# Preparing the batches of a pipelined attention stage step by step instead of all ahead of it

## The edit

Only batch 0 is normalised, transposed and turned into latents ahead of step -3 (for batch 1 the row statistics too). The same work for batches 1, 2 and 3 stands inside steps -3, -2 and -1 of every engine, between the work of the pairs. The fold of the output weights is made in two halves, in steps -1 and 0. The high and low parts of the pairs' weights are made one pair a step, in steps -2 to 3. The loads of rows, pairs and rotation tables are cut into pieces and issued in another order, some from within the steps; the loads for the later sublayers, which had begun in step 0, begin in step 4. The preparation uses PSUM banks 6 and 7, where it had used 2 to 6.

```diff
-        xt_ps, latT_ps, fold_ps = bank[2], bank[3], bank[4:6]
+        xt_ps, lat_ps, latT_ps, fold_ps = bank[6], bank[7], bank[6], bank[7]
...
+            def load_rows(c):
+                at = slice(NT * c, NT * (c + 1))
+                sp.dma_start(x_sb[:, at], x_view[:, at]).then_inc(x_in[c], 16)
+            def load_pairs(first, last):
+                for i in range(2):
+                    sp.dma_start(wqk_raw[:, first:last, i * P:(i + 1) * P],
+                                 wqk_view[:, first:last, 2 * i * P:(2 * i + 1) * P]).then_inc(wqk_in[last - 2], 16)
+            def load_rope(i):
+                for u in range(2):
+                    for f in range(2):
+                        sp.dma_start(rope[bass.ds(HD * u + f, HD // 2, step=2), 2 * i:2 * i + 2],
+                                     t["rope"][HD * u + HD // 2 * f:HD * u + HD // 2 * (f + 1), 2 * i:2 * i + 2]
+                                     ).then_inc(rope_in[i], 16)
+            load_rows(0)
             sp.dma_start(ident[:], t["ident"]).then_inc(ident_in, 16)
             sp.dma_start(wkd[:], t["wkd"]).then_inc(wkd_in, 16)
-            wqk_view = t["wqk"].rearrange("h p n -> p h n")
-            def load_pairs(first, last, done):
-                for i in range(2):
-                    sp.dma_start(wqk_raw[:, first:last, i * P:(i + 1) * P],
-                                 wqk_view[:, first:last, 2 * i * P:(2 * i + 1) * P]).then_inc(done, 16)
-            load_pairs(0, 2, wqk0_in)
-            sp.dma_start(x_sb[:, NT:], x_view[:, NT:]).then_inc(x_in, 16)
+            load_pairs(0, 2)
+            load_rope(0)
+            load_rope(1)
+            load_rows(1)
             sp.dma_start(mask[:], t["mask"]).then_inc(mask_in, 16)
-            sp.dma_start(wvu[:], t["wvu"]).then_inc(wv_in, 16)
-            sp.dma_start(wot[:], t["wot"]).then_inc(wv_in, 16)
-            for u in range(2):
-                for f in range(2):
-                    sp.dma_start(rope[bass.ds(HD * u + f, HD // 2, step=2)],
-                                 t["rope"][HD * u + HD // 2 * f:HD * u + HD // 2 * (f + 1)]).then_inc(rope_in, 16)
-            load_pairs(2, PAIRS, wqk_in)
             def swap_lanes(m, i):
...
                     swap_lanes(m, 0)
                     swap_lanes(m, 1)
-            for at in range(-FRONT, 0):
+            for at in range(-FRONT, 4):
                 step(Step(at))
-            sp.wait_ge(wqk_hi, 3)
-            sp.wait_ge(wqk_lo, PAIRS // 2)
-            sp.wait_ge(wqk_lo2, 1)
+                if at == -3:
+                    load_rows(2)
+                    load_pairs(2, 3)
+                elif at == -2:
+                    load_rows(3)
+                    load_pairs(3, 4)
+                    sp.dma_start(wvu[:], t["wvu"]).then_inc(wv_in, 16)
+                    sp.dma_start(wot[:], t["wot"]).then_inc(wv_in, 16)
+                elif at < 3:
+                    load_pairs(at + 5, at + 6)
+            sp.wait_ge(wqk_hi, PAIRS - 1)
+            sp.wait_ge(wqk_lo, PAIRS)
             sp.wait_ge(late_set, 5)
-            sp.wait_ge(wout_ps, NT)
+            sp.wait_ge(wout_ps, 2)
             sp.wait_ge(lat_ps_done, B)
-            at = 0
+            at = 4
...
-            for c in range(B):
-                inv_std(c + 1, ln1_vareps[:, c], ln1_rstd[:, c])
-                if c == 1:
-                    weights_low(0)
-                    weights_low(1)
+            inv_std(1, ln1_vareps[:, 0], ln1_rstd[:, 0])
+            weights_low(0)
+            inv_std(2, ln1_vareps[:, 1], ln1_rstd[:, 1])
+            weights_low(1)
...
+                if m.at in (-3, -2):
+                    c = m.at + 5
+                    inv_std(c + 1, ln1_vareps[:, c], ln1_rstd[:, c])
+                if -2 <= m.at <= 3:
...
                 row_stats(n, lambda i: x_sb[:, NT * b + i])
             def ln1_stats(c):
+                dve.wait_ge(x_in[c], 16)
...
             def rotate(m, ahead, i):
                 ps = ring_ps[ring_bank(m, 3 * i)]
+                if m.at == -FRONT:
+                    dve.wait_ge(rope_in[i], 64)
...
                     rotate(m, 3, 0)
                 if m.exists(1):
                     row_recip(m, 1, 3)
+                if m.at == -2:
+                    latent_low(1)
+                elif m.at == -1:
+                    latent_low(2)
+                    ln1_centred(3)
                 if m.exists(2):
                     row_max(m, 2, 0)
                 if m.exists(3):
                     rotate(m, 3, 1)
+                if m.at == -3:
+                    ln1_centred(1)
+                    ln1_stats(2)
+                    xt_low(1)
+                elif m.at == -2:
+                    ln1_centred(2)
+                elif m.at == -1:
+                    xt_low(3)
                 if m.exists(2):
                     row_max(m, 2, 1)
+                    if m.at == -2:
+                        xt_low(2)
+                        ln1_stats(3)
                     row_recip(m, 2, 0)
+                if m.at == -1:
+                    latent_low(3)
...
-            dve.wait_ge(x0_in, 16)
             ln1_stats(0)
             ln1_centred(0)
             dve.wait_ge(wkd_in, 16)
             V.tensor_copy(wkd_hi[:], wkd[:])
             dve.drain()
             V.tensor_tensor(wkd_lo[:], wkd[:], wkd_hi[:].bitcast(F32), ALU.subtract).then_inc(wkd_split, 1)
-            xt_low(0)
-            dve.wait_ge(x_in, 16)
-            ln1_stats(1)
-            ln1_centred(1)
-            latent_low(0)
-            ln1_stats(2)
-            xt_low(1)
...
             V.tensor_copy(identb[:], ident[:])
+            xt_low(0)
+            ln1_stats(1)
+            latent_low(0)
             dve.wait_ge(mask_in, 16)
             V.tensor_copy(maskb[:], mask[:]).then_inc(consts, 1)
-            dve.wait_ge(rope_in, 64)
...
-            dve.wait_ge(u_out, U_BASE)
...
+            def latents(c):
+                act.wait_ge(lat_ps_done, c + 1)
+                A.copy(lat_full[:], lat_ps[:])
+                A.copy(lat2[:, c * S:(c + 1) * S], lat_ps[:]).then_inc(lat_hi_done, 1)
+            def latents_by_token(c):
+                act.wait_ge(latT_done, c + 1)
+                A.copy(lat_tok[:, c].rearrange("p (i l) -> p i l", l=LAT),
+                       latT_ps.rearrange("p (i l) -> p i l", l=2 * LAT)[:, :, 0:LAT]).then_inc(u_out, 1)
+            def output_weights(half):
+                act.wait_ge(wout_ps, half + 1)
+                A.copy(w_out[:, 4 * half:4 * half + 4].rearrange("p h d -> p (h d)"), fold_ps[:]).then_inc(wout_done, 1)
             def step(m):
+                if m.at == -3:
+                    latents_by_token(0)
+                    xt_high(1)
+                elif m.at == -2:
+                    latents(1)
+                if m.at == 0:
+                    output_weights(1)
                 if m.exists(1):
                     exponent(m, 1, 2)
                     exponent(m, 1, 3)
+                if m.at == -1:
+                    latents_by_token(2)
+                    xt_high(3)
+                if m.exists(1):
                     pt_copy(m, 1, 0)
                     pt_copy(m, 1, 1)
                 if m.exists(2):
                     exponent(m, 2, 0)
+                    if m.at == -2:
+                        latents_by_token(1)
+                        xt_high(2)
                     exponent(m, 2, 1)
+                if m.at == -2:
+                    latents(2)
+                elif m.at == -1:
+                    latents(3)
                 if m.exists(0):
                     m.wait(act, pv_done, 1, 0, 1)
                     A.copy(u_sb[:], u_ps).then_inc(u_out, 1)
                 if m.exists(1):
                     pt_copy(m, 1, 2)
                     pt_copy(m, 1, 3)
+                if m.at == -1:
+                    latents_by_token(3)
+                    output_weights(0)
+                if -2 <= m.at <= 3:
+                    h = m.at + 4
+                    act.wait_ge(wqk_in[h - 1], 32)
+                    A.copy(by_lane(w_hi[:, h:h + 1]), by_half(wqk_raw[:, h:h + 1])).then_inc(wqk_hi, 1)
             xt_high(0)
-            act.wait_ge(wqk0_in, 32)
+            act.wait_ge(wqk_in[0], 32)
             A.copy(by_lane(w_hi[:, 0:2]), by_half(wqk_raw[:, 0:2])).then_inc(wqk_hi, 1)
-            for c in range(B):
...
+            latents(0)
             over_pairs(step)
...
-                    pe.wait_ge(wqk_hi, 1 if spot < 2 else 3)
-                    pe.wait_ge(wqk_lo, min(spot + 1, PAIRS // 2))
-                    if spot >= PAIRS // 2:
-                        pe.wait_ge(wqk_lo2, 1)
+                    pe.wait_ge(wqk_hi, max(spot, 1))
+                    pe.wait_ge(wqk_lo, spot + 1)
...
+                    if m.at == -FRONT:
+                        pe.wait_ge(lat_lo_done, 1)
...
+                if m.at == -2 and k == 0:
+                    pe.wait_ge(consts, 1)
...
+            def x_transposed(c):
```

(133 more changed lines are left out.)

## The computation

```python
q = einsum('bsd,qd->bsq', x, wq)             # 16 heads of 64
kv_latent = einsum('bsd,ld->bsl', x, w_kv_down)   # 64 wide
k = einsum('bsl,ql->bsq', kv_latent, w_k_up)
v = einsum('bsl,ql->bsq', kv_latent, w_v_up)
q = q * cos + _rotate_half(q) * sin
k = k * cos + _rotate_half(k) * sin
scores = einsum('bhsd,bhtd->bhst', q, k) / sqrt(64) + causal
out = einsum('bhst,bhtd->bhsd', softmax(scores), v)
return einsum('bsq,dq->bsd', out.reshape(B, S, H * D), wo)
```

## Where the time went without the edit

| what | value |
|---|---|
| median of the runs | 612.51 us |
| the profiled execution's own time | 611.34 us |
| its span in the profile | 609.5 us |
| mean granted clock of TensorE | 0.994 |
| TensorE (PE) busy | 563.0 us, 92% |
| VectorE (DVE) busy | 329.0 us, 54% |
| ScalarE (ACT) busy | 333.2 us, 55% |
| GpSimd (POOL) busy | 373.7 us, 61% |
| granted clock from 35 to 50 us, 50 to 55, 55 to 60 | 1.00, 0.74, 0.92 |
| TensorE busy in 35 to 40 us, 40 to 45 | 2.69 us, 2.14 us |

### Its profile

How to read it: one execution, slowest core, us unless ns; L and a number is a source line. 1 busy time by engine, 2 the same in 40 slices (tenths; PEclk the granted TensorE clock), 3 DMA queues, 4 the chain that set the end, 5 groups by cost and what they waited for, 6 DMA issues and landing times.

```text
span 609.5 us, 10278 instructions
## 1 busy us (share of the span) xinstructions
PE 563.0 (92%) x3612; PEld 384.6 (63%) x3612; DVE 329.0 (54%) x907; ACT 333.2 (55%) x845; POOL 373.7 (61%) x515
## 2 busy tenths in 40 slices
PE   2858999999999999999999999899999989999994
PEld 1524556566656666565666566575757577869874
DVE  4536665757775668666576754202012136656743
ACT  2415666676766676666766666446262635462340
POOL 4215757566987667895768884275358684646622
PEclk9998999999999999999999999999999999999998
DMA  8311232222111111111111110000000000000001
GB/s 202 87 53 52 88 122 91 92 75 70 53 53 54 44 61 43 62 36 70 35 52 53 53 53 1 1 1 1 1 1 1 0 1 2 1 1 19 19 0 35
DMA packets 19340, 26.53 MB, mean 44 GB/s; under 512 B 3220, under 2 KB 10004, under 8 KB 19032
## 3 DMA queue, kind: packets, MB, share of 16 engines
q1 hardware_dynamic: 19288, 25.86, 13.1%
HBM read 8.03 MB, written 1.05 MB: 15 GB/s over the span
## 4 chain that ended last, share of the span: by engine, by line
PE 59%; POOL 18%; DVE 7%; DMA 6%; issue 5%; ACT 3%; DVEq 1%; SPq 1%; POOLq 0%; ACTq 0%
PE banks L1192 10%; PE banks L1023 10%; PE banks L1030 9%; PE banks L1069 8%; DMA rope_s<-rope_b 5%; POOL probs L407 5%; PE banks L1214 3%; POOL yc L416 3%; POOL xns L416 3%; PE banks L1080 3%; POOL k_rot L399 3%; PE banks L1238 2%; DVE rope_b L578 2%; PE banks L1012 2%; POOL x_sb L429 1%
## 5 line engine op out<-in xcount | busy, mean ns | idle before, releaser
L819 ACT ACTIVATE probs<-banks,negmax 128x512 f32<-128x512 f32 (+3 forms) x256 | 132.2, 525 | 65.4 <-DVE negmax L584 62.7
L407 POOL TENSOR_SCALAR probs<-probs,recip 128x512 f32<-128x512 f32 (+3 forms) x256 | 132.9, 535 | 51.8 <-DVE recip L590 51.7
L584 DVE TENSOR_REDUCE negmax<-banks 128x2 f32<-128x1024 f32 (+3 forms) x128 | 102.3, 820 | 61.8 <-PE banks L1023 61.7
L1030 PEld LDWEIGHTS banks<-ident,probs 128*128 128x128 f32 x640 | 69.1, 141 | 68.4 <-issue 39.3
L1030 PE MATMUL banks<-ident,probs 128*128 128x128 f32 x640 | 97.6, 283 | 5.8 <-POOL probs L407 4.2
L1023 PE MATMUL banks<-k_rot,q_rot 64*128 64x256 f32 (+3 forms) x512 | 96.7, 476 | 2.9 <-POOL k_rot L399 2.9
L1069 PE MATMUL banks<-pt,lat_tok 128*64 128x256 f32 (+3 forms) x512 | 76.0, 439 | 0.0
L399 POOL TENSOR_TENSOR q_rot<-rope_a,rope_s 128x512 f32<-128x512 f32 x32 | 40.8, 1275 | 49.6 <-DMA rope_s<-rope_b 49.5
L375 POOL TENSOR_TENSOR rstd<-vareps,minus_half 128x4 f32<-128x4 f32 x28 | 28.9, 1033 | 55.8 <-DVE vareps L535 55.6
L830 ACT COPY pt<-banks 128x512 f32<-128x512 f32 x64 | 38.0, 594 | 38.5 <-PE banks L1030 38.5
L578 DVE TENSOR_TENSOR rope_b<-banks,rope 128x512 f32<-128x512 f32 x64 | 44.0, 687 | 17.1 <-PE banks L1001 14.0
(11 more groups left out here) (152 smaller groups left out, 915.3 us busy)
## 6 DMA issues: line engine op xcount, KB each, us to landing
rope_s<-rope_b SPq DMA_DIRECT2D x128, 128.0 KB, 2.0
w<-in_w SPq DMA_DIRECT2D x2, 768.0 KB
rope<-in_rope SPq DMA_DIRECT2D x4, 256.0 KB, 10.4
we<-in_we SPq DMA_DIRECT2D x2, 512.0 KB
out_x<-x_sb SPq DMA_DIRECT2D x4, 256.0 KB, 2.4
x_sb<-in_x SPq DMA_DIRECT2D x1, 768.0 KB, 6.4
wqk_raw<-in_wqk SPq DMA_DIRECT2D x2, 384.0 KB, 11.9
wvu<-in_wvu SPq DMA_DIRECT2D x1, 512.0 KB, 7.4
```

The source lines that it names most:

```text
L407: last = nc.gpsimd.tensor_scalar(cols, cols, recip[:, par, k, u:u + 1], 1.0, ALU.mult, ALU.mult)
L584: V.tensor_reduce(negmax[:, par, k], score_ps[k % 2][:, :, 0:n], AX.X, ALU.max, negate=True).then_inc(max_done, 1)
L819: last = A.activation(probs[par][:, u, query_tile_at(j):query_tile_at(j + 1)], score_ps[k % 2][:, u, 0:P * (j + 1)], ACT.Exp, bias=negmax[ ...
L1030: last = tr(ps[:, at + (j - kt) * P:at + (j - kt + 1) * P], probs[m.parity(ahead)][:, u, query_tile_at(j) + kt * P:query_tile_at(j) + (kt ...
```

## A guess before measuring

The first 63 us were taken as bound by serial preparation, then by pipeline latency. Starting 23.4 us sooner, less 7.4, 7 and 2, leaves 7; less 2 for splitting and clock, about 5 us gain: 607.5 us, 80% range 602.5 to 612.5.

## Timing with the edit

Run time went up by 1.2%.

The kernel became slower: 618.99 us (617.06 to 622.34, 4 runs) against 612.35 us (611.48 to 612.74), a ratio of 1.0116 with a 95% interval of 1.0071 to 1.0162. The profiled execution took 619.21 us, its span is 617.4 us, and TensorE's mean granted clock is 0.971.

The account below looks back on a forecast made before the run.

Parts of the forecast that it names:

- the estimate of how far steps -3 to 0 stretch: Filling steps with the moved preparation: 7.4, 7 and 2 us longer, taken off the 23.4 us gained.
- The earlier start: Start of the pipeline: step -3 begins at about 12 us instead of 35.43, 23.4 us sooner.
- The estimate for steps -3 and -2: First two filling steps: 25 us in place of 17.6, as insertions wait for one another in each engine's order.
- The estimate for step -1: Last filling step before step 0: 17 us in place of 9.9, with the moved preparation in it.
- Step 0: Step 0 was to take 2 us more, for the second half of the fold.
- The sum: TensorE's moved work: 14 us for three batches, 15 with batch 0's fold, part of it falling into gaps.
- Splitting and clock: Another 2 us lost to weight splitting by pair on GpSimd in steps 0 to 3 and a lower granted clock.
- The opposite case: Interleaved waits stretch steps -3 to 0 by over 24 us, not 16, clock low: about 614 us; slower had 0.13.
- the steady steps and the later sublayers stay as they are: After the filling steps: no change in time expected.

## Review

### Why the prediction was wrong

Forecast were 607.5 us (602.5 to 612.5) and a gain of 5 us; the kernel took 618.99 us against 612.35. The step that failed is the estimate of how far steps -3 to 0 stretch when the preparation waits in them: 16.4 us were taken off for it, and it was 31.3.

**The main cause.** Preparing batches 1 to 3 inside the steps that fill the pipeline costs 20 us, and splitting the weights pair by pair there costs 10 us; the earlier start that both buy is worth 24.6 us, and the sum is a loss. With the preparation left out of the changed kernel it took 600.13 us (ratio to the kernel before 0.979, against 1.0116 with it), and with the splitting left out as well 588.79 us (0.9625). In the profiled executions the two costs fall on the steps like this, in us (the changed kernel less the run without preparation, and that less the run without either; the last column is the run without either less the kernel before):

| steps | before | changed | preparation adds | splitting adds | left, compared with before |
|---|---|---|---|---|---|
| -3 and -2 | 17.6 | 29.6 | 10.9 | 1.9 | -0.8 |
| -1 | 9.9 | 24.8 | 10.5 | 4.2 | 0.2 |
| 0 | 10.7 | 15.0 | -1.5 | 3.7 | 2.1 |

The two are not independent. In step -1 VectorE's low part of batch 2's latents stands behind a rotation that had waited 4.39 us for the projection, and the projection had waited for its low weights. The splitting's share is measured without the preparation.

**The earlier start: right.** Step -3 was to begin at about 12 us instead of 35.43, 23.4 us sooner. It began at 10.80, and with preparation and splitting both left out, where it began at 10.65, 22.8 of the 24.8 us reached the end: the kernel took 588.79 us where the kernel before took 611.58 on the same chip.

**The estimate for steps -3 and -2: too small.** They were put at 25 us in place of 17.6. They took 29.6 (10.80 to 40.44), 12.0 more instead of 7.4. That the insertions would wait for one another was foreseen, not how often. The last product of batch 1's latents waits for a low part that stands behind the row statistics of batch 2, and these had waited 2.66 us for a load which is issued only after the first rotations (issued at 17.57 us, statistics at 20.52); how much of the 20 us the later loads cost was not measured by itself; the transposes of batch 2 wait for a normalisation behind a rotation; and the next projection stood still for 4.31 us, for the low weights of its pair.

**The estimate for step -1: the largest miss.** It was put at 17 us and took 24.8, in place of 9.9. In it TensorE waits 2.2 us for the low part of batch 2's latents, 0.6 for ScalarE's copy of them, 1.4 for the low part of batch 3's rows and 3.0 for that of its latents, with the heads' work of the step queued behind each. Here the lower clock does add: filling TensorE's waits with matmuls that nobody reads shortened this step by 3.3 us and step 0 by 1.9. In step -2 the same fillers raised the clock from 0.50 to 1.00 from 28 to 36 us and the step took 21.74 us, unchanged.

**Step 0: the fold right, its weights not.** It was put at 2 us more, for the second half of the fold, and took 4.3 more. With preparation and splitting left out it took 2.1 us more than before (12.8 against 10.7), so that term was right. The rest is splitting, which adds 3.7 us to this step, while the preparation, done by then, takes 1.5 off.

**The sum counted one engine's time.** It counted 15 us of TensorE work and asked how much of it fits into gaps. With TensorE doing its transposes and products of the three batches at their places, and the other engines' parts left out, the kernel took 601.14 us, 1 us more than with none of it. TensorE's own instructions thus account for about 1 us of the 20 in that run, whose clock was also higher: there TensorE was busy for 36.3 us in steps -3 to 0, at a mean granted clock of 0.96, and in the changed kernel for 46.6 us, at 0.78. The rest comes with the work of VectorE, ScalarE and GpSimd, with the lower clock beside the waits, and with the chain through all four: statistics, inverse deviation, normalisation, transposes, high part, low part, product, two copies, low part, transposes, copy. TensorE's waits at the three kinds of instruction of this chain add up to 14.0 us. The preparation made VectorE 11.5 us busier in these steps, ScalarE 6.7 and GpSimd 3.3, so no single one of them accounts for 20 us; how the cost divides between their work and the hand-overs was not measured.

**Splitting and clock: 2 us foreseen.** The splitting alone measured 10 us. The forecast looked for it in steps 0 to 3, but 6.1 of its 9.9 us lie in steps -3 to -1; the splits begin in step -2. Each pair's high part stands last in ScalarE's step and the low part last in GpSimd's, and the next step opens with the projection that needs both. In the loop of the kernel before, this work had mostly lain beside the preparation; of its high parts one copy, 1.18 us at 29.75, stood in the chain that ended last. The lower clock was foreseen and is worth 5.7 us in steps -3 to 0 and about 2 to 3 us in the whole kernel, at the clocks that the fillers reached; how much a full clock throughout would bring was not measured.

**The opposite case was named in its direction.** It had steps -3 to 0 stretch by over 24 us in place of 16 and gave about 614 us; by the forecast's own sum, 607.5 and 8 more, that is about 615. They stretched by 31.3 us (69.5 against 38.3). The 13% given to slower was too low: a forecast gain of 5 us out of a lead of 23.4 is the difference of two large numbers, and the larger uncertainty lay in the one that was only estimated.

**The sum with measured terms**, in the profiled executions: 24.6 earlier; 12.0, 14.9, 4.3 and, in steps 1 to 3, 1.2 us longer. That is 32.4 - 24.6 = 7.8 us, against spans of 617.4 and 609.5. That the steady steps and the later sublayers stay as they are was right: from step 4 on only 0.1 us is added.

Moving one wait alone did not help: with VectorE's reciprocal ahead of the batch's work in steps -2 and -1, step 1 began 3.5 us earlier, but the kernel took 620.13 us (ratio 1.0094, inside the interval of the changed kernel). The lead was 3.5 us at step 2 as well, 2.7 at step 3 and 1.2 at steps 4 and 5; why steps 2 and 3 took longer (12.5 and 12.1 us, against 11.8 and 10.6) was not traced.

### What to carry to other kernels

Before moving a setup into the filling steps of a pipeline, count the hand-overs between engines in it, and not only its time on the busiest engine. In a loop over several batches the hand-overs of one batch can overlap with the next one's, while among the steps each stands in the order of four engines, and the pipeline's own chain waits behind it; this reading fits the 14.0 us of waits, but no run tried another placement of the whole preparation. Here the placement turned a lead of 24.6 us into a loss of 7. What a step needs first (here the weights of its projection) must not be made last in the step ahead of it; leaving the splitting out gave back 10 us, with the preparation left out too.

### What the runs showed of the hardware

In these traces the granted clock of a window is no measure of TensorE's pace until it has fallen once. In the kernel before, the products of 512 columns from 35.43 us on start 0.59, 0.43 and 0.43 us apart, under a granted clock of 1.00; in the chain of the changed kernel they take 0.24 us each at 80.8 us, also under 1.00. The former is the pace of the lower level, 1.2 GHz, the latter near that of 2.4 GHz. The Trainium skill, "TensorE: Matmul & The Clock Gate" (section "Wait — 56ns, not 53.3ns?"), gives 426.7 ns from start to start at 512 columns for a cold array and 215.7 ns for a warm one; the first agrees with the 0.43 us between the products at 41 us in the changed kernel, the second roughly with the 0.24. Its section "What's actually happening" says that the throttled state is the default. The traces agree with it: the first products of every run were at the slow spacing, except in the run with fillers ahead of them. The rise is not in the record either. With TensorE's part of the preparation alone, products of 512 columns start 0.43 us apart at 17.24, 0.30 at 17.67 and 0.24 at 17.97, and the granted clock reads 1.00 throughout. So the spacing of equal matmuls is the safer reading, and the means of 0.971 and 0.994 count both kernels' slow beginnings as full speed.

Unread matmuls held the clock only while they lasted: with 39 of them in the waits the granted clock was 1.00 from 24 to 36 us, and 0.50 again from 40 to 48 us, after a window from 36 to 40 us in which TensorE was busy for 0.27 us.
